# Down steps placed between small matmuls, and a finer order for the last chunks of a recurrence

**Profile.** How to read it: one execution, slowest core, us unless ns; L and a number is a source line. 1 busy time by engine, 2 the same in 40 slices (tenths; PEclk the granted TensorE clock), 3 DMA queues, 4 the chain that set the end, 5 groups by cost and what they waited for, 6 DMA issues and landing times.

```text
span 161.5 us, 4650 instructions; the slowest of 8 cores (154.7 to 161.5 us)
## 1 busy us (share of the span) xinstructions
PE 112.8 (70%) x2023; PEld 71.5 (44%) x2052; DVE 97.7 (60%) x276; ACT 70.8 (44%) x128; POOL 11.8 (7%) x18
## 2 busy tenths in 40 slices
PE   0059797868979999954685099998977860089821
PEld 0045274334753334554663074487866720085410
DVE  0771489859699999999980010033787786414261
ACT  3077679997846666980012010045465340001410
POOL 3000000000000000000000000000404413402000
PEclk9999999999999999975555558999999997559997
DMA  4791000000001699700047990000000000000004
GB/s 109 195 323 54 2 0 0 6 0 0 4 4 23 79 157 188 93 6 4 4 74 136 154 142 22 0 4 4 8 4 4 4 0 0 0 0 0 0 0 130
DMA packets 5747, 7.82 MB, mean 48 GB/s; under 512 B 736, under 2 KB 3168, under 8 KB 5728
## 3 DMA queue, kind: packets, MB, share of 16 engines
q1 hardware_dynamic: 5728, 7.54, 23.7%
HBM read 6.94 MB, written 0.59 MB: 47 GB/s over the span
## 4 chain that ended last, share of the span: by engine, by line
PE 53%; DVE 14%; ACT 13%; issue 10%; POOL 5%; DMA 3%; SPq 0%; DVEq 0%; ACTq 0%
PE ps L903 18%; PE ps L943 8%; PE ps L1070 5%; PE ps L1097 5%; PE ps L1040 4%; PE ps L908 4%; PE ps L1085 3%; POOL orr L326 3%; DMA xin<-in_x_dram 3%; PE ps L1018 3%; PE ps L1128 2%; DVE region_conv L607 2%; DVE region_conv L815 2%; ACT region_norm L381 2%; ACT region_conv L370 1%
## 5 line engine op out<-in xcount | busy, mean ns | idle before, releaser
L607 DVE SCALAR_TENSOR_TENSOR region_conv<-ps,vecs,region_conv 128x506 f32<-128x506 f32 (+2 forms) x24 | 17.0, 740 | 1.2 <-ACT region_conv L364 1.2
L943 PE MATMUL ps<-hid,wdown 128*128 128x512 f32 x36 | 17.5, 633 | 0.0
L903 PE MATMUL ps<-xnT,wup 128*128 128x512 f32 x36 | 16.6, 614 | 0.0
L481 ACT ACTIVATE region_wu<-ps 128x384 f32<-128x384 f32 x8 | 3.9, 491 | 28.5 <-PE ps L1070 28.5
L791 DVE TENSOR_TENSOR region_norm<-gdiag,ps 128x128 f32<-128x128 f32 x8 | 2.3, 282 | 22.9 <-PE ps L1085 22.9
L1128 PE MATMUL ps<-wo,region_conv 128*128 128x128 f32 x32 | 5.8, 355 | 11.0 <-DVE region_conv L820 10.1
L396 ACT ACTIVATE hid<-ps 128x512 f32<-128x512 f32 x18 | 10.7, 597 | 5.2 <-PE ps L903 5.1
L903 PE MATMUL ps<-hn,wproj 128*128 128x512 f32 x24 | 11.6, 606 | 1.1 <-DVE hn L593 1.1
L1085 PE MATMUL ps<-kp,region_wu 32*32 32x64 f32 x256 | 6.9, 240 | 7.3 <-issue 5.7
L488 ACT ACTIVATE region_lanes<-ps 128x512 f32<-128x512 f32 x8 | 4.7, 593 | 14.1 <-PE ps L1097 14.1
L943 PEld LDWEIGHTS ps<-hid,wdown 128*128 128x128 f32 x36 | 7.1, 205 | 8.2 <-issue 8.1
(11 more groups left out here) (142 smaller groups left out, 218.4 us busy)
## 6 DMA issues: line engine op xcount, KB each, us to landing
gates<-scratch_gate_dram SPq DMA_DIRECT2D x8, 512.0 KB, 12.5
wup<-in_wup_dram SPq DMA_DIRECT2D x1, 576.0 KB, 7.7
wdown<-in_wdown_dram SPq DMA_DIRECT2D x1, 576.0 KB, 8.5
xin<-in_x_dram SPq DMA_DIRECT2D x2, 256.0 KB, 4.2
out_dram<-xin SPq DMA_DIRECT2D x2, 256.0 KB, 2.4
cst<-in_consts_dram SPq DMA_DIRECT2D x1, 416.0 KB, 5.3
hid<-in_wproj_dram SPq DMA_DIRECT2D x1, 388.0 KB, 5.9
gates<-in_wo_dram SPq DMA_DIRECT2D x1, 128.0 KB, 7.6
```

The lines of the kernel that those rows point to most:

```text
L607: ins = dve.scalar_tensor_tensor(out=to, in0=src, scalar=w, in1=to, op0=ALU.mult, op1=ALU.add)
L903: pe.matmul(bank(*job), lhs, rhs, start=True, stop=True).then_inc(filled(*job), 1)
L943: ins = pe.matmul(bank("yT", hf), wdown[:, m * P:(m + 1) * P], hid[:, n * HALF:(n + 1) * HALF], start=(m == 0), stop=(m == BLKS - 1))
```

**Timings so far.**

- time, median of 3 runs: 164.51 us (163.57 to 164.56)
- span of the profiled execution on its slowest core, core 3: 161.5 us
- spans of the 8 cores: 154.7 to 161.5 us
- TensorE matmul busy: 112.8 us (70%) x2023
- VectorE busy: 97.7 us (60%) x276
- ScalarE busy: 70.8 us (44%) x128
- GpSimd busy: 11.8 us (7%) x18
- chain that ended last: PE 53%, DVE 14%, ACT 13%, issue 10%, POOL 5%, DMA 3%

**Reference program.**

```python
xn = layernorm(x)                                  # no weights
h = rmsnorm(layernorm(xn, ln1_g, ln1_b)) * rms_in_w
q, k, v = (silu(causal_conv4(h @ W)) for W in (Wq, Wk, Wv))
q, k = l2norm(q) * 32 ** -0.5, l2norm(k)
g, beta = -exp(A_log) * softplus(h @ Wa + dt_bias), sigmoid(h @ Wb)
for t in range(256):                               # per sequence and head; 4 heads, S is 32 x 64
    S = S * exp(g_t)
    S = S + outer(k_t, (v_t - k_t @ S) * beta_t)
    o_t = q_t @ S
x1 = xn + (rmsnorm(o) * o_norm_w * silu(h @ Wg)) @ Wo
a = gelu(layernorm(x1, ln2_g, ln2_b) @ W2 + b2) + x1
f = shared_experts(xn) + sum(gate_e * down_e(gelu(up_e(xn))) for e in top4_of_16)
out = x + a + f
```

**Modification.** The nine down steps of the first token half no longer follow chunk 0 in one run: steps 0 to 3 stand one behind each `mergeZ`, steps 4 and 5 behind `solve`, 6 to 8 in chunks 0 and 1. Steps 9 to 14 move into chunks 3 to 6; 15 to 17 stay behind the recurrence, one each between the steps of the second norm. VectorE's first five products move ahead of the key and value transposes, the others into the chunk loop. Chunks 6 and 7 are normalised one by one (`UNITS`): chunk 6's output is set aside, chunk 7's is taken straight from PSUM by ScalarE and VectorE. The first half's residual and second norm stand earlier, the PSUM jobs of the tail lie in other banks, and on TensorE the last output projection stands behind the first half's final turn.

```diff
-PRODUCTS_AT = [[], [10], [11], [12], [13], [14], [15], [16]]
+UNITS = [(0, 2), (2, 2), (4, 2), (6, 1), (7, 1)]
+ON_VECTOR = 5
+PRODUCTS_AT = [[6, 7], [8], [10], [11], [12, 13], [14], [15, 16], [17]]
 GATES = BLKS - 1
 
 
...
-    for hf in range(2):
-        put(7 - hf, "yT", hf)
-        put(7 - hf, "y", hf)
-    for e in range(2):
-        for k, name in enumerate(("enc", "h2T", "w2", "final")):
-            put((0, 1, 2, 4)[k], name, e)
+    put(6, "yT", 0)
+    put(7, "y", 0)
+    put(7, "enc", 0)
+    put(7, "h2T", 0)
+    put(6, "yT", 1)
+    put(7, "w2", 0)
+    put(7, "final", 0)
+    put(0, "enc", 1)
+    put(1, "h2T", 1)
+    put(2, "w2", 1)
+    put(6, "y", 1)
+    put(3, "final", 1)
...
+        def o_of(c, n):
+
+            if c < NC_SEQ - 2:
+                return so[:, c:c + n, 0, :]
+            return so[:, NC_SEQ - 1:NC_SEQ, NC_SEQ - 1 - c, :]
...
             def out_norm(m):
 
+                c, n = UNITS[m]
                 pool.wait_ge(oms_ready, m + 1)
-                cut = slice(8 * m, 8 * m + 8)
+                cut = slice(4 * c, 4 * (c + n))
                 rsqrt_into(orr[:, cut], oms[:, cut], omr[:, cut], K_EPS).then_inc(orr_ready, 1)
 
...
+            norm2(0)
             out_norm(2)
-            norm2(0)
             out_norm(3)
+            out_norm(4)
             norm2(1)
 
 
...
+            def move_o(m):
+
+                c, n = UNITS[m]
+                act.wait_ge(*copied("so", c + n - 1))
+                act.wait_ge(*full_of("so", c + n))
+                for lo in (0, 2 * C):
+                    act.activation(so[lo:lo + C, c:c + n, 0, :], so[lo:lo + C, c:c + n, 1, :], ACT.Copy) \
+                        .then_inc(o_moved, 1)
+
+            def take_last_o():
+
+                c = NC_SEQ - 1
+                act.wait_ge(*full_of("so", c))
+                b = place["so", c][0]
+                for lo in (C, 3 * C):
+                    act.activation(so[lo:lo + C, c, 0, :], ps[lo:lo + C, b, 0:SEQ * VD], ACT.Copy).then_inc(o_moved, 1)
+
             def square_o(m):
 
-                if m < PARTS - 1:
-                    act.wait_ge(*full_of("so", 2 * m + 2))
-                two = slice(2 * m, 2 * m + 2)
-                for c in (2 * m, 2 * m + 1):
-                    act.wait_ge(*copied("so", c))
-                for lo in (0, 2 * C):
-                    ins = act.activation(so[lo:lo + C, two, 0, :], so[lo:lo + C, two, 1, :], ACT.Copy)
-                    ins.then_inc(o_moved, 1)
-                act.wait_ge(o_moved, 2 * m + 2)
-                act.activation(on.rearrange("p (c w) -> p c w", c=NC_SEQ)[:, two, :], so[:, two, 0, :], ACT.Square,
-                               scale=VD ** -0.5).then_inc(osq_ready, 1)
+                c, n = UNITS[m]
+                if c < NC_SEQ - 2:
+                    act.wait_ge(o_moved, 2 * m + 2)
+                elif c == NC_SEQ - 2:
+                    act.wait_ge(late_o_taken, 4)
+                else:
+                    act.wait_ge(o_moved, 2 * m)
+                    act.wait_ge(late_o_taken, 6)
+                act.activation(on.rearrange("p (c w) -> p c w", c=NC_SEQ)[:, c:c + n, :], o_of(c, n),
+                               ACT.Square, scale=VD ** -0.5).then_inc(osq_ready, 1)
 
...
+            take_wu(0)
+            take_wu(1)
+            for c in range(NC_SEQ - 1):
+                take_so(c)
+                if c + 2 < NC_SEQ:
+                    take_wu(c + 2)
+                if c == 2:
+                    take_yT(0)
+                    move_o(0)
+                    square_o(0)
+                if c == 4:
+                    move_o(1)
+                    square_o(1)
+                if c == 6:
+                    move_o(2)
+                    square_o(2)
+                    square_o(3)
+            take_last_o()
+            square_o(4)
...
+            def product(n):
+
+                hf, m = STEPS[n]
+                dve.wait_ge(gates_loaded[(m - 1) // 4], 32 * (hf + 1))
+                dve.wait_ge(*copied("up", n))
+                h = hid[:, n * HALF:(n + 1) * HALF]
+                dve.tensor_tensor(h, h, gates[:, (m - 1) * HALF:m * HALF], ALU.mult).then_inc(hid_ready, 1)
+
+            for n in ROUTED[:ON_VECTOR]:
+                product(n)
+
...
-            def product(n):
-
-                if n in ROUTED:
-                    at_ = ROUTED.index(n)
-                    hf, m = STEPS[n]
-                    dve.wait_ge(gates_loaded[(m - 1) // 4], 32 * (hf + 1))
-                    dve.wait_ge(*copied("up", n))
-                    h = hid[:, n * HALF:(n + 1) * HALF]
-                    dve.tensor_tensor(h, h, gates[:, (m - 1) * HALF:m * HALF], ALU.mult).then_inc(hid_ready, 1)
-
-            for n in ROUTED[:4]:
-                product(n)
...
             def out_mean(m):
+                c, n = UNITS[m]
                 dve.wait_ge(osq_ready, m + 1)
-                dve.tensor_reduce(oms[:, 8 * m:8 * m + 8], on_c[:, 2 * m:2 * m + 2], AX.X, ALU.add) \
+                dve.tensor_reduce(oms[:, 4 * c:4 * (c + n)], on_c[:, c:c + n], AX.X, ALU.add) \
                     .then_inc(oms_ready, 1)
 
+            def set_o_aside():
+
+                c = NC_SEQ - 2
+                dve.wait_ge(*copied("so", c))
+                for h in (1, 3, 0, 2):
+                    r = slice((h ^ 1) * C, (h ^ 1) * C + C)
+                    dve.tensor_copy(so[r, c + 1, 1, :], so[r, c, h % 2, :]).then_inc(late_o_taken, 1)
+
+            def take_last_o():
+
+                c = NC_SEQ - 1
+                dve.wait_ge(*full_of("so", c))
+                b = place["so", c][0] + 1
+                for lo in (0, 2 * C):
+                    dve.tensor_copy(so[lo:lo + C, c, 0, :], ps[lo:lo + C, b, 0:SEQ * VD]).then_inc(late_o_taken, 1)
+
             def out_turn(m):
 
+                c0, n = UNITS[m]
                 dve.wait_ge(orr_ready, m + 1)
-                two = slice(2 * m, 2 * m + 2)
-                o4 = so[:, two, 0, :].rearrange("p c (s v) -> p c s v", s=SEQ)
-                sc = bc_last(orr[:, 8 * m:8 * m + 8].rearrange("p (c s) -> p c s", c=2), VD)
+                two = slice(c0, c0 + n)
+                o4 = o_of(c0, n).rearrange("p c (s v) -> p c s v", s=SEQ)
+                sc = bc_last(orr[:, 4 * c0:4 * (c0 + n)].rearrange("p (c s) -> p c s", c=n), VD)
                 dve.tensor_tensor(on_c[:, two], o4, sc, ALU.mult).then_inc(on_ready, 1)
                 dve.wait_ge(on_ready, m + 1)
                 for v2 in range(2):
                     ogc = by_seq(og[:, v2 * N:(v2 + 1) * N])
-                    for c in (2 * m, 2 * m + 1):
+                    for c in range(c0, c0 + n):
                         ins = dve.transpose(ogc[:, :, c, :], on_c[:, c, :, v2 * C:(v2 + 1) * C])
                 ins.then_inc(oT_ready, 1)
                 dve.wait_ge(oT_ready, m + 1)
...
-            for n in ROUTED[4:BLKS - 1]:
-                product(n)
             take_mq(0)
             for c in range(NC_SEQ):
                 if c + 1 < NC_SEQ:
                     take_mq(c + 1)
-                if c == 4:
-                    add_ffn(0)
                 for n in PRODUCTS_AT[c]:
                     product(n)
-                if c >= 2 and c % 2 == 0:
-                    out_mean(c // 2 - 1)
-                if c >= 3 and c % 2:
-                    out_turn((c - 3) // 2)
-            residual(0)
-            product(len(STEPS) - 1)
+                if c == 2:
+                    out_mean(0)
+                if c == 3:
+                    out_turn(0)
+                if c == 4:
+                    out_mean(1)
+                if c == 5:
+                    out_turn(1)
+                    add_ffn(0)
+                if c == 6:
+                    residual(0)
+                    out_mean(2)
+            set_o_aside()
+            out_turn(2)
+            out_mean(3)
+            take_last_o()
             normalise2(0)
-            out_mean(3)
             out_turn(3)
+            out_mean(4)
+            out_turn(4)
             residual(1)
             normalise2(1)
             add_ffn(1)
             sum_residuals(0)
+            output(0)
             sum_residuals(1)
-            output(0)
             output(1)
 
 
...
-            hold()
             for q in range(PARTS):
                 pe.wait_ge(*copied("mergeX", q))
+                hold()
                 merge("mergeZ", q, HB, lambda k, s, c: inv4[k, s, c, :],
                       lambda k, s, c: mx_c[k, q, s, c % 2, :])
-
+                down(q)
 
...
                 if c < 2:
-                    beside = place["so", c][0] + 1
-                    pe.wait_ge(free[beside], len(plan[beside]))
+                    pe.wait_ge(*copied(*(("mergeZ", 3), ("mergeX", 3))[c]))
...
             def project_out(e):
-                pe.wait_ge(og_ready, 2 * (e + 1))
+                pe.wait_ge(og_ready, (2, len(UNITS))[e])
...
+            def fill(*steps):
+
+                for n in steps:
+                    down(n)
+
```

(42 more changed lines are left out.)

**Outcome.** Change in run time: +5.0%.

The changed kernel took 172.06 us (171.58 to 173.07, 4 runs) against 164.53 us (163.57 to 164.92, 4 runs): 1.050 times the time, 95% interval 1.040 to 1.059. It is slower by about 7.5 us, where 7.7 us less had been forecast.

A forecast was written before the change was run, and what follows sets the result against it. TensorE's chain was to bound the kernel up to the last state matmuls (change 0, within 3 us), then a serial VectorE, ScalarE and GpSimd chain (minus 7.5 to minus 8.5 us): 156.8 us, range 152.0 to 161.5.

The forecast's parts named there:

- the stops under the reload: TensorE up to the last state matmuls: an issue gap of about 5 us stays; this stretch sums to 0, within 3 us.
- the count of the tail: From last state matmul to last output projection: 10.3 us against 13.7, minus 3.4 us.
- An issue gap of about 5 us stays in some form: TensorE before the last state matmuls: first gate reload starts some 8 us earlier, second apart from it; about 5 us remains.
- The way to the slower side: Merges and chunk 1: reload makes two 6 us gaps, downs at half clock, recurrence 9 us later, 166 us; slower, chance 0.05.
- Downs 0 to 3 go into gaps of 3.6 us, so most leaves the lump: Merges: four down steps fill TensorE gaps, so most of their 3.4 to 4 us leaves the 9.08 us run of nine.
- Six more come into the recurrence, about 5 us: Chunk loop: down steps 9 to 14 move in ahead of the last state matmul, adding about 5 us.
- My count from last state matmul to output projection is 10.3 us, against 13.7: Tail: one chunk normalised instead of two, GpSimd's 1.63 us power shrinks to about 1, first-half work leaves: minus 3.4 us.
- Behind it about minus 3.9: After the last output projection: the last turn has its own bank and no downs ahead, about minus 3.9 us.
- the 0 to 1.5 allowed: Last output projection, 3.78 us before: may gain 0 to 1.5 us with TensorE busier.
- The three terms: Tail: minus 3.4 us to the projection, about minus 3.9 behind it, projection gain 0 to 1.5; together given as minus 7.5 to minus 8.5.

The follow-up runs named there:

- first comparison: The changed kernel against the kernel before, 4 runs each, on the chip used ahead of the experiments: 172.06 us against 164.53 us.
- the second chip: The changed kernel run again, unchanged, on another chip as yardstick for the follow-up runs: 176.12 us against 170.00 us for the kernel before, ratio 1.037.

**Why the prediction was wrong.**

The change was forecast to save 7.7 us, nothing up to the last state matmul and 7.5 to 8.5 us behind it. The kernel became 5.0% slower, 7.5 us. By the medians of the cores it lost 8.1 us up to the last state matmul and saved 1.4 behind it, so two terms of the sum failed: the stops under the reload, of which one was priced and two came, and the count of the tail.

**The main cause** of the slower time is the second part of the gate reload, which loads the gates of the second token half over those of the first. VectorE's eighth gate product releases it; the change moved that product from ahead of the chunk loop into chunk 1. The reload (two transfers of 512 KB, about 180 GB/s) then ran in chunks 2 and 3. Meanwhile TensorE's next 16 KB of instructions did not come: on the slowest core no instruction packet started for 9.4 us, from 103.7 to 113.1, the moment the reload's last packets ended. TensorE stopped inside the matmuls of `move(3)` for 3.50 us on that core (2.5 to 5.7 us over the eight cores), and the granted clock fell from 1.00 to 0.50 in the stop, which cost 2.5 us more on the next four steps: 6.0 us in all. With products 6 to 8 put back ahead of the loop and nothing else altered, the stop was gone on all eight cores, the ratio to the kernel before went from 1.037 to 1.001, about 6 us of 170, and the loop from 46.5 to 40.7 us by the median of the cores. That is the whole net loss. The two ratios are of different chips, with the kernel before at 170.0 and 169.8 us, and the second has no interval; but the loops are clear of each other, 45.8 to 48.2 us on the eight cores against 39.8 to 42.4. The front part alone in the kernel before (five products early, down steps 0 to 8 spread) gained 1.5%; the rest of the change still eats this up: against it the loop is 5.7 us longer (40.7 against 35.0) and the end 2.6 us shorter (31.7 against 34.3).

**Point by point.**

- "An issue gap of about 5 us stays in some form", because the first reload starts 8 us earlier and the second apart from it. This is the first step that failed. That the reload and the gap of 5.27 us go together had been read rightly from the trace of before (the gaps of 1.57 and 2.07 us stand there without it, at a DMA share of 0.02), but two stops apart were priced as one. There were two: 7.73 us in the merges and 3.50 in chunk 3. The way to the slower side had named just this (two gaps, half-clock down steps, the recurrence 9 us later) and was held for unlikely, at 0.05. It came true, with the last state matmul 11 us later on the slowest core (139.4 against 128.4). Even this way ended at 166 us, not 172, since it kept the gain of the tail.
- "Downs 0 to 3 go into gaps of 3.6 us, so most leaves the lump." Not on the way it was meant. These gaps are stops in TensorE's own list, waits for its next instructions, and not room between them. With the reload held back until the merges were done, the four steps made the merges 19.2 us instead of 13.1 (same chip): only one stop of about 2 us fell away for 8 us of steps. They took 2.0 us each (the way to the slower side had 1.7), not 0.85 to 1.0, since the clock was at 0.50, as it had been since 71 us; from the first merge to the first solve it took 25.4 instead of 12.6 us on the slowest core. Yet this stage was not the loss: with this front part alone in the kernel before, the merges took the same 25.0 us and the kernel took 1.5% less (0.985, 0.976 to 0.994), because the loop fell from 47.9 us (kernel before, first comparison) to 35.0. The loop ran at full clock from 100 us on (core 2), its largest stop was 1.06 us, and the lump was three steps of 2.77 us instead of nine of 9.08. A stage that grows by 12 us can be paid back by the next one. With all down steps and the first reload undone, but the eighth product still in chunk 1, the kernel stayed at 1.044.
- "Six more come into the recurrence, about 5 us." The size can't be read off singly: in the changed kernel, with the six steps taken behind the loop again the loop was as long as with them, 46.5 us. The reason the trace gives is that chunk 5's projection waits for the output chain of chunks 2 and 3, 8.2 us over ScalarE, VectorE and GpSimd, and the steps partly stood in this wait.
- The projection's move into chunk 5 was not priced at all. TensorE stood 2.5 us ahead of it on every core, and just as long with the reload's stop taken away. With the projection back in chunk 6 this wait was 0.55 us and the ratio 1.013 against 1.037, so the place costs up to 2.4%. The stop in chunk 3 was shorter there too (3.4 against 4.1 us by the medians) and that run was on another chip, so the size is a rough one. Whether it adds to the first cause was not tried.
- "My count from last state matmul to output projection is 10.3 us, against 13.7" (the last projection is meant). This is the second step that failed. Measured 15.3 on the slowest core, and 14.9 to 15.4 on the eight cores with the reload's stop taken away, so the first cause does not explain it. By the trace, VectorE took the mean of chunks 4 and 5 0.6 us after the last state matmul (140.08 us), where the kernel before has it 1.6 us ahead (126.74 against 128.4): in the new order the first half's residual and its statistics, 138.15 to 140.1 us, stand before it. GpSimd then did the second norm's power first (1.05 us) and the power of chunks 4 and 5, still 1.63 us, after it; the two chunks taken singly followed with 1.09 and 1.01 us. The forecast had one power, shrunk to about 1, on this way. The gated output was ready at about 152.7 us, and TensorE, in its order, still did the first half's turn and the turn of the experts' sum (until 154.9). No run changed this order, so this account is read from one trace and not tested.
- "Behind it about minus 3.9." The own bank did remove the wait of 2.88 us, but the end fell from 15.6 to 14.5 us only: the second half's two turns and W2 ran at half clock, 1.11, 2.08 and 1.11 us. That the missing down steps let the clock fall there was not tested. The projection gained 1.8 us, a little over the 0 to 1.5 allowed. The three terms also add up to minus 7.3 to minus 8.8, not 7.5 to 8.5; this is too little to matter.

Behind the last state matmul the change thus saved 1.3 us on the slowest core (31.8 against 33.1), where 7.5 to 8.5 were forecast; the missing 6 to 7 us are nearly half of the whole miss of 15.2 us. What would be left with both costs gone (products ahead of the loop and projection in chunk 6) was not tried.

**What to carry to other kernels.**

When work moves, look at what its semaphore releases and where that will run: here a 0.7 us product in another place put 1 MB of transfers onto a stretch with many small TensorE instructions, and that cost 6 us. Put such transfers where TensorE runs few, large matmuls: here, among the down steps, the same 1 MB made no stop. And judge a stage by the end of the next one: the longest growth in the trace, 10 to 13 us in the merges, was not the loss, and only running the parts alone told it.

**What the runs showed of the hardware.**

TensorE's stops fall at fixed places in its instruction list: on each core of the changed kernel behind the same matmul of a merge (on three of the eight it was short, 1.2 to 2.0 us, and a third stop followed behind 126 more matmuls, of up to 3.70 us), and in chunk 3 one matmul short of the end of `move`. The page counts 16 packets and 0.26 MB on the instruction queue, 16 KB each. Between the stops in the merges of the kernel before (68.89, 72.58, 76.05 us) lie 127 matmul records each, with 128 and 127 weight loads. Ahead of the reload such a stop lasted 1.6 to 2.1 us there (1.4 to 2.3 over the eight cores); under the reload it lasted up to 10.3 us (the changed kernel on the second chip). The Trainium skill, "Advanced Engine Details and Errata", ISA Cache, gives cache lines of 16 KB or 256 instructions; by that a stop is a wait for the next line, and the trace agrees in size and place. The packets of the instruction queue bear it out: in the eleven traces all 286 stops of over 1.2 us from the merges on end 1.05 to 1.76 us behind the end of such a packet. The packet itself is not slow under the reload: it took 1.26 us in chunk 3 of core 3, against 1.02 to 1.34 us in the merges of the kernel before. It starts late: on the 16 cores of the changed kernel's two profiles 7.3 to 11.1 us behind the one before it where the reload runs in chunks 2 and 3, against 3.6 to 4.4 us for the next one. What in the DMA engines holds it back, no record here shows.

From 84 to 92 us core 3 of the changed kernel shows TensorE busy 4.00 of 4.00 us in each stretch, with down steps and 16x16 merges in turn, and a granted clock of 0.50 all the while; it reached 1.00 at 95 us. In the kernel before, where nine down steps in a row began at 95.7 us, it was at 0.50 in 96 to 98 us, 0.97 in 98 to 99 and 1.00 from there on. "TensorE: Matmul & The Clock Gate" of the Trainium skill, Part 1, lets the clock follow how busy TensorE has been; here busy time in the profile alone did not tell it.
